# Cross-attention with LoRA on one core: the order of the SyncE transfers between the query stage and the first attention step

## The diff under test

SyncE's program alone is changed. The three transfers of `load_q(0, 0, 0)` and the three of `load_q(0, 0, 1)` are issued during the last query chunk, after 2 and after 4 context blocks are turned. `load_ctx(1)` follows after all 8, then the last `store_q`, then (in step (-1, 0)) the two key copies, and after these the six transfers of batch 1's queries and the wait for all query stores. The other engines get a function that does nothing in place of `second_queries`. No transfer is added or removed.

```diff
-        def run_steps(eng, step, wo_factors):
+        def run_steps(eng, step, second_queries, wo_factors):
             full = ({"A", "D", "V", "T", "N", "Q"}, {"A", "D", "G", "T", "K", "C", "N", "Q"})
             step(-1, 0, (set(), {"K"}))
+            second_queries()
             step(-1, 1, ({"V", "T", "N"}, {"T", "K", "C", "N"}))
...
-            for n in range(QS):
+            for n in range(QS - 1):
                 store_q(GROUPS - 1, n)
...
-            sp.wait_ge(q_done, GROUPS * 2 * RH)
-            load_q(0, 0, 0)
+            for h, turned in ((0, 2), (1, 4)):
+                sp.wait_ge(ct_turned, turned)
+                load_q(0, 0, h)
             sp.wait_ge(ct_turned, KC)
             load_ctx(1)
-            load_q(0, 0, 1)
-            load_q(0, 1, 0)
-            load_q(0, 1, 1)
-            for par in range(2):
-                sp.wait_ge(q_stored[par], GROUPS * QS // 2 * 32)
+            store_q(GROUPS - 1, QS - 1)
+
+            def second_queries():
+                sp.wait_ge(q_done, GROUPS * 2 * RH)
+                load_q(0, 1, 0)
+                load_q(0, 1, 1)
+                for par in range(2):
+                    sp.wait_ge(q_stored[par], GROUPS * QS // 2 * 32)
...
-            run_steps(sp, step, wo_factors)
+            run_steps(sp, step, second_queries, wo_factors)
...
-            run_steps(pool, step, lambda: None)
+            run_steps(pool, step, lambda: None, lambda: None)
...
-            run_steps(pe, step, wo_factors)
+            run_steps(pe, step, lambda: None, wo_factors)
...
-            run_steps(act, step, wo_factors)
+            run_steps(act, step, lambda: None, wo_factors)
...
-            run_steps(dve, step, wo_factors)
+            run_steps(dve, step, lambda: None, wo_factors)
```

## What the kernel has to compute

```python
def _lora_linear(x, W, A, B):
    return x @ W + SCALING * (x @ A @ B)
q = _lora_linear(hidden_states, Wq, Aq, Bq)      # (16, 112, 1024) -> 32 heads
k = _lora_linear(traces, Wk, Ak, Bk)             # (16, 375, 256) -> 8 heads
v = _lora_linear(traces, Wv, Av, Bv)
k = jnp.repeat(k, groups, axis=1); v = jnp.repeat(v, groups, axis=1)
scores = jnp.einsum('bhqd,bhtd->bhqt', q, k) / jnp.sqrt(HD)
attn = jax.nn.softmax(scores, axis=-1)
context = jnp.einsum('bhqt,bhtd->bhqd', attn, v)
out = _lora_linear(context, Wo, Ao, Bo)
return hidden_states + out
```

## The kernel as it stood

| What | Value |
|---|---|
| median of three runs | 1052.14 us (1052.12 to 1054.42) |
| the profiled execution: time, span | 1053.82 us, 1051.8 us |
| TensorE matmuls, busy | 973.5 us (93%) |
| VectorE, ScalarE, GpSimd busy | 583.5 us (55%), 433.4 us (41%), 320.3 us (30%) |
| SyncE's DMA queue (q1), share of 16 engines | 40.8%, 110.16 MB |
| transfers of the context of one batch (L475), each batch | 1344 KB and 156 KB |
| chain that ended last | TensorE 73%, VectorE 12%, issue 4%, DMA 4% |
| mean granted TensorE clock | 0.965 |

### One profiled run, no edit

One profiled execution on the slowest core, in us unless ns is written; L12 is line 12 of the kernel. 1 busy time (PEld: TensorE's weight loads), 2 busy tenths in 40 slices (PEclk: granted clock), 3 DMA queues, 4 the chain that ended last, 5 costly groups with the idle time before them and its releaser, 6 DMA issues.

```text
span 1051.8 us, 15943 instructions
## 1 busy us (share of the span) xinstructions
PE 973.5 (93%) x5904; PEld 802.1 (76%) x5904; DVE 583.5 (55%) x1005; ACT 433.4 (41%) x843; POOL 320.3 (30%) x276
## 2 busy tenths in 40 slices
PE   6989999938899999999999999999999757989998
PEld 5879999937788787887887887877878534768886
DVE  5661221336677676676676676677667643333331
ACT  3341221302555555556556555565556433201000
POOL 1201000000335345355354453453543445300000
PEclk9999999969999999999999999999999767989999
DMA  6729523352251642542543444344243441466652
GB/s 194 232 82 247 169 75 105 108 141 60 71 123 44 143 113 48 136 110 68 116 111 89 94 111 107 76 110 117 68 114 83 111 122 51 136 223 198 197 162 80
DMA packets 106004, 124.73 MB, mean 119 GB/s; under 512 B 30048, under 2 KB 89568, under 8 KB 105936
## 3 DMA queue, kind: packets, MB, share of 16 engines
q1 hardware_dynamic: 102076, 110.16, 40.8%
q10 hardware_dynamic: 3860, 13.67, 3.5%
HBM read 87.59 MB, written 29.82 MB: 112 GB/s over the span
## 4 chain that ended last, share of the span: by engine, by line
PE 73%; DVE 12%; issue 4%; DMA 4%; ACT 3%; SPq 1%; POOL 0%; ACTq 0%; DVEq 0%; POOLq 0%
PE ps L686 10%; PE ps L687 10%; PE ps L688 10%; PE ps L877 8%; PE ps L892 8%; PE ps L865 7%; PE ps L826 5%; PE ps L828 4%; PE ps L830 4%; PE ps L771 4%; DVE maxima L1263 4%; DVE k_stack L1192 3%; PE ps L927 2%; DMA q_scratch<-q_out_lo 2%; DMA out_dram<-residual 1%
## 5 line engine op out<-in xcount | busy, mean ns | idle before, releaser
L1263 DVE TENSOR_REDUCE maxima<-ps 112x1 f32<-112x375 f32 x512 | 269.3, 542 | 92.9 <-PE ps L877 84.4
L1055 ACT ACTIVATE probs<-ps 125x448 f32<-125x448 f32 x384 | 207.8, 543 | 169.0 <-PE ps L865 168.1
L666 POOL TENSOR_TENSOR prob_sum<-probs 125x448 f32<-125x448 f32 x128 | 146.4, 1159 | 351.9 <-ACT probs L1055 350.4
L877 PE MATMUL ps<-k_stack,q_stack 96*112 96x376 f32 x512 | 185.7, 363 | 36.3 <-DVE maxima L1263 20.0
L865 PE MATMUL ps<-q_stack,k_stack 97*125 97x448 f32 x384 | 147.2, 384 | 11.6 <-DVE a_stack_o L1141 4.3
L672 POOL TENSOR_TENSOR prob_sum<-prob_sum,probs 125x448 f32<-125x448 f32 x128 | 147.5, 1159 | 26.2 <-ACT probs L1055 24.6
L877 PEld LDWEIGHTS ps<-k_stack,q_stack 96*112 96x112 f32 x512 | 92.2, 180 | 60.4 <-DVE maxima L1263 41.6
L826 PE MATMUL ps<-wv_hi,ct_hi 128*125 128x256 f32 x384 | 112.1, 292 | 0.1
L830 PE MATMUL ps<-wv_hi,ct_lo 128*125 128x256 f32 x384 | 109.1, 284 | 0.0
L828 PE MATMUL ps<-wv_lo,ct_hi 128*125 128x256 f32 x384 | 109.0, 284 | 0.0
L1186 DVE TENSOR_TENSOR ct_lo<-ps,ct_hi 128x375 fp32r<-128x375 f32 x128 | 70.2, 548 | 55.3 <-ACT ct_hi L992 55.3
(11 more groups left out here) (80 smaller groups left out, 1423.7 us busy)
## 6 DMA issues: line engine op xcount, KB each, us to landing
ctx_in<-in_ctx_dram SPq DMA_DIRECT2D x16, 1344.0 KB
q_stack<-q_scratch SPq DMA_DIRECT2D x96, 224.0 KB, 5.9
x_in<-in_x_dram SPq DMA_DIRECT2D x8, 896.0 KB, 8.8
q_scratch<-q_out_hi SPq DMA_DIRECT2D x16, 448.0 KB, 2.8
q_scratch<-q_out_lo SPq DMA_DIRECT2D x16, 448.0 KB, 3.8
attn_scratch<-attn SPq DMA_DIRECT2D x32, 224.0 KB, 4.2
attn_rows<-attn_scratch SPq DMA_DIRECT2D x14, 512.0 KB, 4.8
inv_tile<-inv_scratch SPq DMA_DIRECT2D x56, 128.0 KB, 4.8
```

The source lines that it names most:

```text
L877: mm = pe.matmul(ps[0:NQ, NAT + i % 2, 0:NTE], qst[nxt][0:STK, g, rr * NQ:(rr + 1) * NQ], kst[nxt][0:STK, g, :], start=True, stop=True)
L1055: act.activation(probs[:, c, j, :], ps[0:TR, score_bank(i), 0:QH], ACT.Exp, scale=SM).then_inc(exp_done, 1)
L1263: dve.tensor_reduce(maxima[:, h, i:i + 1], ps[0:NQ, NAT + i % 2, 0:NT], AX.X, ALU.max).then_inc(max_done, 1)
```

## Timing with the edit

Change in run time: -1.0%.

The changed kernel took 1041.97 us, the median of four runs (1036.86 to 1044.60), against 1052.13 us for the kernel before (1050.64 to 1054.42): ratio 0.9896, 95% interval 0.985 to 0.9942. Predicted were 1042.8 us in a range of 1038.2 to 1046.3. The profiled span is 1042.1 us, 9.7 us less than before. Of all executions in this study one stands apart, the third of e1 with 1522.92 us at a mean granted clock of 0.581; it is left out of e1's median and ratio.

A forecast was written before the change was run, and what follows sets the result against it. TensorE bounds the kernel, except for a gap ended by the key copy, late behind twelve stack loads and a context load in one queue. Score at 216.75 instead of 226.09: 1052.14 - 9.3 = 1042.8 us, range 1038.2 to 1046.3.

The forecast's parts named there:

- Step 1: Batch 0's six stack loads go beside the last query chunk, landing by 202.3, with the chunk charged nothing.
- The rival of the slowed chunk: Early loads double the last chunk's 6.9 us beside them, so the gain is only 2.4 us, 1049.7 us; chance 4%.
- Steps 2 and 3: Context load issued at 200.95, landing 208.5; last stores behind it land at 211.8, costing 4.95 us through ScalarE's wait.
- The rival in which stores do not wait in line: Last stores overtake the context's reads in the queue, so the gain is 14.2 us, 1037.9 us; chance 5%.
- Step 4: Key copy issued at 213.85 into an empty queue, takes 2.8 us, lands 216.65; first natural score at 216.75.
- Step 5: Batch 1's six loads, behind the second key copy, are issued from 216.4 to about 220 and there by 225.
- The clock: Behind the shorter gap TensorE's clock still falls to half, as in the 5.5 us before, and the price stays.
- the rival's 2.4 us: TensorE's clock does not fall behind the shorter gap: 2.4 us more gain, 1040.4 us; chance 10%.
- The sum: First natural score moves from 226.09 to 216.75, a gain of 9.3 us carried to the kernel's end.

The follow-up runs named there:

- e1: Against the kernel before, only batch 1's six stack loads moved behind the key copies; median 1044.0 us, ratio to before 0.9929.
- e2: Against the kernel before, only batch 0's six stack loads moved ahead, beside the last query chunk; median 1043.0 us, ratio to before 0.9929.
- e6: Against the changed kernel, the last store put ahead of the context load and nothing else moved; median 1035.9 us, ratio to before 0.9854.
- e4: Against e6, batch 1's context load also moved behind the first key copy; median 1034.8 us, ratio to before 0.9849.
- e3: Against the changed kernel, ScalarE's wait for all query stores moved to just before it overwrites their buffers; median 1036.5 us, ratio to before 0.9854.
- e5: e4 with e3's later ScalarE wait for the query stores; median 1034.7 us, ratio to before 0.9842; timed again 1032.52 us, 0.9837.
- the second series: Changed kernel, e5 and e8 timed again on one chip beside the kernel before: 1040.91, 1032.52 and 1033.00 us against 1049.10.
- e7: e1 with batch 1's six stack loads issued only when both key copies have landed; median 1042.9 us, ratio to before 0.9926.
- e8: e5 with batch 1's stack loads held until batch 1's context has landed; median 1030.8 us, ratio 0.9806; timed again 1033.00 us, 0.9836.

## Review

### Why the prediction was right

**What bounds.** The copy's landing behind a full queue ended the gap: shown, since e1, e2 and e6 shift the first score with what is ahead of the copy, and since in e4 the copy goes into an empty queue, lands in 2.9 us and TensorE follows.

**Step 1, stacks beside the last chunk.** Predicted: issued from 195.25 on, landed 202.3, the chunk charged nothing. The turns kept their 0.94 us. The rival of the slowed chunk falls.

**Steps 2 and 3, the store behind the context.** Predicted landing 211.8; measured 203.26 + 8.99 = 212.25, with the first key matmul itself 0.27 us later than before. The wait of about 10 us was 10.21. That this cost is on the path was shown by e3 and e6. The rival in which stores do not wait in line falls: a store that took 3.9 us took 9.0.

Counted from the first key matmul, the sum for the store was right within 0.2 us, since every byte ahead of the store, and its own, was in it. The two rates in it were right only together, which is luck. Neither shows alone: from 204 on the queue moved 285, 279, 257 and 201 GB/s in four stretches of 2 us, between the 246 charged for loads and the 322 charged for stores, and slower towards the end.

The same way of counting missed by 2.7 us in e1 and by 1.7 in e2, where a copy stood behind 3.83 MB. Set against the kernel before, it gives 203.4 + 2.85 + 4.29 / 0.246 = 223.7 us for a copy that landed at 226.0. What it leaves out is the transfer's own bytes and those of its twin, issued while the queue was still full: 0.385 MB, an estimated 1.6 us. In e1 the 1.1 us for the loads behind come on top; of the 2.3 us missing in the kernel before, 0.7 stay open. I could have seen that in the rows, since the 246 GB/s were read over a stretch in which both copies moved. The change itself was spared this error, because there the copy goes into an empty queue and was charged the measured time of its kind.

**Step 4, the copy.** Predicted 2.8 us, measured 2.6. Score at 216.75 predicted, 217.06 measured, 0.27 of the difference being the later start.

**Step 5, batch 1's loads.** They were issued from 216.89 to 219.87 and the slowest needed 5.6 us, so they were there by 225, long before their reader. No wait for them appears.

**The clock.** I expected it to fall in the shorter gap, and it did: 5.14 us at half clock behind the score. In e6, after 4.49 us of idleness, it stood near half for 3.4 us, as in e1 after 11.28 us. In e3 and e5, with gaps of 2.75 and 0.54 us, no low stretch follows. The 14 us behind the first score, of e3 and then of e5:

```profile
218.01:232.00 13.99, 12.92 (x96) 12.25 (x97) 10.02 (x20) 2.19 (x5) 0.00 (x0) 1.00 0.50 113
```

```profile
215.58:230.00 14.42, 12.41 (x90) 11.56 (x91) 11.71 (x23) 2.78 (x7) 0.00 (x0) 1.00 0.87 208
```

From the first score to the first context turn of batch 1 the changed kernel takes 7.98 us and e3 5.74. So the rival's 2.4 us is real, 2.2 as measured, but no kernel here got it with a gap above 2.75 us, and the change leaves 5.15 and 0.98.

**The sum.** 9.3 us in the seam, measured 9.30. The median fell by 10.2 us, and by 8.2 in the second series, both within what the runs' spread allows. The range held it. That the last decimals of the seam agree is chance: the same kernel profiled again gives 9.52.

### What to carry to other kernels

When the wait that ends a gap is a transfer behind others in one queue, put down the bytes ahead of it and its own, and those of a twin issued right behind it, and then look at which of the moved transfers some other engine waits for. Here the reorder gained 9.3 us and left some of its gain lying, because a store that ScalarE waited for had gone behind a large load: 1.9 us came back by storing first (e6), 4.0 by moving ScalarE's wait (e3). Storing first, copying next, loading the large block after that and moving the wait to the instruction that needs it gave 6.2 us more in the seam. A wait placed at the start of a stage is worth checking against the first instruction that overwrites what it guards.

### What the runs showed of the hardware

**A landing comes later than the bytes ahead over the mean rate.** A copy behind 3.83 MB landed when 4.21 MB had moved at 245 GB/s, its own bytes and its twin's among them (e7), and 1.1 us later when six loads were issued behind it (e1). The 1.54 MB context load ended with stretches at 117 and 53 GB/s (e8). The Trainium skill (DMA: Bandwidth & Descriptors, Why a DMA increments its semaphore by 16 and not by 1) says that the participating engines finish independently and the semaphore counts them all; that fits both, but no run here looked at single engines. So the uneven share of the context's rows as the cause of its tail stays open, and so does why the load lost less than the copy to what was issued behind it.

**The spread of the runs goes with the clock.** Runs of the unchanged kernel lay between 1046.10 and 1056.28 us on one chip. In the profiles, the time from the first score to the end fell from 825.0 us in the changed kernel to 816.4 in e3, more than the 2.4 us that I had set for the clock behind the gap, with the mean clock rising from 0.970 to 0.976. Much of that lies far from the seam: from 605 to 815 us behind the first score the granted clock was 0.89 in the kernel before and in the changed one, and 0.92 in e3. Low stretches also come and go where the kernels are alike. The stretch from 50 to 80 us, of the kernel before and then of e3:

```profile
50.00:80.00 30.00, 26.89 (x155) 23.72 (x154) 19.07 (x28) 11.97 (x19) 2.41 (x1) 1.00 0.36 108
```

```profile
50.00:80.00 30.00, 25.90 (x138) 23.07 (x137) 16.07 (x23) 9.89 (x15) 0.00 (x0) 0.89 0.44 135
```

The program ahead of the query stage's end is the same in both, and yet e3 reached its keys at 206.41 instead of 201.23. The clock is not all of that: e5 reached them at 206.19 with a granted clock of 1.00 from 50 to 80 us and 0.96 from 80 to 120. So a profile's span alone can hide or feign 5 us, and the seam measured from a fixed instruction was the better gauge. Why such stretches appear in one run and not in the next was not tried.
